# The last stage of a routed-expert block: one of the two weightings per token goes from VectorE to ScalarE

**Trace summary.** How to read it: one execution, slowest core, us unless ns; L and a number is a source line. 1 busy time by engine, 2 the same in 40 slices (tenths; PEclk the granted TensorE clock), 3 DMA queues, 4 the chain that set the end, 5 groups by cost and what they waited for, 6 DMA issues and landing times.

```text
span 2534.4 us, 64610 instructions
## 1 busy us (share of the span) xinstructions
PE 2146.2 (85%) x19438; PEld 1778.7 (70%) x19439; DVE 1756.9 (69%) x4852; ACT 1059.5 (42%) x2481; POOL 1509.9 (60%) x1835
## 2 busy tenths in 40 slices
PE   4539999999999999999999999999995999999950
PEld 3427777777777777777777777777774888899950
DVE  3446787778777777777787777778774444455558
ACT  0004444444444444444444444444442545555530
POOL 0233666666666666666666666666664656566640
PEclk9769999999999999999999999999997999999985
DMA  7891000000000000000000000000004565411136
GB/s 168 201 192 42 16 16 16 20 12 12 13 15 18 14 12 12 12 11 16 9 9 11 11 13 12 9 11 10 11 14 149 166 186 156 141 39 32 32 78 194
DMA packets 182305, 133.69 MB, mean 53 GB/s; under 512 B 42986, under 2 KB 161413, under 8 KB 182276
## 3 DMA queue, kind: packets, MB, share of 16 engines
q10 hardware_dynamic: 89760, 62.00, 10.3%
q1 hardware_dynamic: 55908, 59.26, 7.8%
q0 software_dynamic: 36608, 12.07, 2.6%
HBM read 79.67 MB, written 68.51 MB: 58 GB/s over the span
## 4 chain that ended last, share of the span: by engine, by line
PE 58%; DVE 18%; issue 8%; POOL 4%; ACT 3%; DMA 3%; SPq 2%; ACTq 2%; DVEq 1%; POOLq 0%
PE ps L573 14%; PE ps L787 7%; PE ps L582 6%; PE ps L635 6%; PE ps L794 6%; PE ps L650 4%; PE ps L616 3%; PE ps L594 3%; ACT big L835 3%; PE ps L643 2%; PE ps L585 2%; DMA big<-slots_x 2%; DVE rc L1310 2%; DVE sums L1301 2%; POOL rs L1011 2%
## 5 line engine op out<-in xcount | busy, mean ns | idle before, releaser
L573 PE MATMUL ps<-qm,wide 128*82 128x164 f32 x4096 | 668.3, 306 | 13.7 <-DVE qm L1344 10.5
L573 PEld LDWEIGHTS ps<-qm,wide 128*82 128x82 f32 x4096 | 551.2, 152 | 37.3 <-issue 22.5
L835 ACT ACTIVATE big<-ps 82x656 f32<-82x656 f32 x512 | 364.7, 712 | 412.6 <-PE ps L573 408.0
L1224 DVE TENSOR_REDUCE mx<-ps 82x4 f32<-82x656 f32 x512 | 411.8, 835 | 61.0 <-PE ps L616 49.2
L1046 POOL DMA_INDIRECT slots_x<-x,scu x256 | 366.8, 1433 | 101.5 <-issue 101.5
L1098 POOL DMA_INDIRECT choice_y<-big,eu x228 | 264.2, 1159 | 187.6 <-DVE big L1485 86.0
L941 ACT ACTIVATE big<-ps,b1c 128x128 f32<-128x128 f32 x912 | 261.1, 368 | 243.7 <-PE ps L787 160.8
L1065 POOL TENSOR_TENSOR qk<-wide 128x656 f32<-128x656 f32 x64 | 143.5, 2242 | 273.8 <-DVE wide L1322 273.8
L787 PE MATMUL ps<-big,wide 128*128 128x128 f32 x1824 | 255.6, 284 | 20.2 <-ACT big L941 17.1
L787 PEld LDWEIGHTS ps<-big,wide 128*128 128x128 f32 x1824 | 230.4, 194 | 30.9 <-ACT big L941 27.0
L794 PE MATMUL ps<-wide,big 128*128 x1824 | 250.7, 281 | 0.3
(11 more groups left out here) (178 smaller groups left out, 3432.8 us busy)
## 6 DMA issues: line engine op xcount, KB each, us to landing
wide<-in_w SPq DMA_DIRECT2D x128, 256.0 KB
slots_x<-zeros ACTq DMA_DIRECT2D x4, 5289.0 KB, 54.3
big<-slots_x ACTq DMA_DIRECT2D x228, 64.5 KB
choice_y<-zeros ACTq DMA_DIRECT2D x32, 328.0 KB
store<-in_x SPq DMA_DIRECT2D x64, 108.0 KB
big<-choice_y ACTq DMA_DIRECT2D x16, 320.0 KB
wide<-choice_y ACTq DMA_DIRECT2D x16, 320.0 KB
slots_x<-x,scu POOLq DMA_INDIRECT x256, 3.7
```

Source lines behind the costliest of these rows:

```text
L573: ins = pe.matmul(bank(p, j, HALF, g * N, (g + 1) * N), keys[p][:, j, g, s * HALF:(s + 1) * HALF], qm[p][:, g, :], start=True, stop=True)
L835: act.activation(pT[p][:, s, 4 * half:4 * half + 4, :].rearrange("p (b g) n -> p b (g n)", b=2), R[p][0:HALF, 2 * half:2 * half + 2, 0:2 * ...
L1224: dve.tensor_reduce(mx[p][:, s, :].rearrange("p (g j r) -> p j g r", g=2, j=4)[:, b:b + 2, :, HD], R[p][0:HALF, b:b + 2, 0:2 * N].rearrang ...
```

**Starting point.**

| what | value |
|---|---|
| time, median of 3 runs | 2530.06 us |
| the profiled execution's own time | 2536.24 us |
| its span in the trace | 2534.4 us |
| first weighting of the last stage starts | 2456.1 us |
| last weighting of the last stage ends | 2531.4 us |
| VectorE busy, whole span | 1756.9 us (69%) |
| ScalarE busy, whole span | 1059.5 us (42%) |

**Reference program.**

```python
# x: what the layers before have summed up; y: the results of the experts, 128 numbers each
ys = y[ef, posc] * (gf * keep)[:, None]                  # two rows per token, each times its gate
moe_out = ys.reshape(T, TOP_K, H).sum(axis=1).reshape(B, S, H)
return x + moe_out
...
h = h + _L0_ffn_ref(_layernorm(h, axis=-1), ...)
```

**Modification.** ScalarE multiplies the first row of each token by its gate into `tmpd`, in four operations a step. VectorE's first four operations take the second row, its gate and the residual into `fin`; in place of its other four, one operation over 82 x 512 adds `tmpd` to `fin`. ScalarE still issues the loads, now between its weightings: three loads stand ahead of the loop, and the load of a buffer is issued after the weighting of the next step, when VectorE has finished the buffer. A new semaphore, `first_scaled`, tells VectorE that ScalarE's weightings of a step are done.

```diff
+        first_scaled = sem("first_scaled")
...
             y = choice_y.rearrange("(t q k) c -> q t k c", q=HALF, k=2)
-            with act.Fori(0, B // 8) as it:
+
+            def load_choices(p, tile):
+                for q0, q1 in PARTS:
+                    act.dma_start(yl[p][q0:q1, :, :, :], y[q0:q1, bass.ds(tile, 4)]).then_inc(yl_in[p], 16)
+
+            def scale_first(it, p):
+                act.wait_ge(yl_in[p], it * 32 + 32)
+                for t in range(4):
+                    ins = act.activation(tmpd[p][:, t, :], yl[p][:, t, 0, :], ACT.Identity,
+                                         scale=gate[:, bass.ds(it * 32 + (8 * p + 2 * t), 1)])
+                ins.then_inc(first_scaled, 1)
+
+            act.wait_ge(gate_done, 1)
+            for p in range(BUFS - 1):
+                load_choices(p, 4 * p)
+            with act.Fori(0, B // 8 - 1) as it:
                 for p in range(BUFS):
-                    act.wait_ge(fin_ready, it * BUFS + (p + 1))
-                    for q0, q1 in PARTS:
-                        act.dma_start(yl[p][q0:q1, :, :, :], y[q0:q1, bass.ds(it * 16 + 4 * p, 4)]).then_inc(yl_in[p], 16)
+                    scale_first(it, p)
+                    act.wait_ge(fin_ready, it * BUFS + (p + BUFS))
+                    load_choices((p + BUFS - 1) % BUFS, it * 16 + 4 * (p + BUFS - 1))
+            last = B // 8 - 1
+            for p in range(BUFS):
+                scale_first(last, p)
+                if p == 0:
+                    act.wait_ge(fin_ready, last * BUFS + BUFS)
+                    load_choices(BUFS - 1, last * 16 + 4 * (BUFS - 1))
...
                     dve.wait_ge(yl_in[p], it * 32 + 32)
                     dve.wait_ge(fin_out[p], it * 32 + 32)
                     for t in range(4):
-                        ins = dve.scalar_tensor_tensor(tmpd[p][:, t, :], yl[p][:, t, 0, :],
-                                                       gate[:, bass.ds(it * 32 + (8 * p + 2 * t), 1)],
+                        ins = dve.scalar_tensor_tensor(fin[p][:, t, :], yl[p][:, t, 1, :],
+                                                       gate[:, bass.ds(it * 32 + (8 * p + 2 * t + 1), 1)],
                                                        resid[:, bass.ds(it * 16 + (4 * p + t), 1), :].rearrange("p o c -> p (o c)"),
                                                        ALU.mult, ALU.add)
                     ins.then_inc(fin_step, 1)
                     dve.wait_ge(fin_step, it * BUFS + (p + 1))
-                    for t in range(4):
-                        ins = dve.scalar_tensor_tensor(fin[p][:, t, :], yl[p][:, t, 1, :],
-                                                       gate[:, bass.ds(it * 32 + (8 * p + 2 * t + 1), 1)], tmpd[p][:, t, :],
-                                                       ALU.mult, ALU.add)
-                    ins.then_inc(fin_ready, 1)
+                    dve.wait_ge(first_scaled, it * BUFS + (p + 1))
+                    dve.tensor_tensor(fin[p][:, :, :], fin[p][:, :, :], tmpd[p][:, :, :], ALU.add).then_inc(fin_ready, 1)
```

**Outcome.** Run time went down by 0.72%.

The changed kernel takes 2511.23 us (median of 4 runs, from 2507.61 to 2522.15); the kernel before, 2534.68 us in the same comparison (median of 4, from 2529.89 to 2540.70). The ratio is 0.9928, with a 95% interval from 0.9904 to 0.9952: faster by 0.7%, or some 18 us (12 to 24 us); the two medians by themselves lie 23.5 us apart, which is inside that interval.

What follows compares the result with a forecast made beforehand. VectorE was taken to pace the last stage at 1.9 us a step, with ScalarE and transfers close behind. About 2.0 us a step saves 32 x 0.36 us = 11.5 us, giving 2518.5 us, between 2512 and 2528 us.

Steps and rivals of the forecast that it cites:

- VectorE paces the stage: Last stage: VectorE's two groups of four operations follow 0.15 us apart, 2.36 us a step; loads and stores keep up.
- one step's saving is 0.46 us on VectorE, 14.7 us in all: Last stage: first group and wait 1.28 us plus an addition of about 0.62 us, 1.9 us a step over 32 steps.
- three close limits: Last stage: VectorE 1.9 us, ScalarE 1.95 us, transfers 1.8 us a step; expected about 2.0 us, 11.5 us saved.
- the two other limits: Last stage: ScalarE at 1.95 us and transfers at 1.8 us a step come close to setting the pace.
- The limit of the transfers: Last stage: 0.50 MB a step at 279 GB/s at most, or 1.8 us a step.
- The outcome held most likely: Whole kernel: a change within 0.5%, chance 0.53; faster by over 0.5% got 0.42, slower 0.05.
- no gain would come if ScalarE's weightings did not overlap: Last stage, strongest way to no gain: ScalarE needs 4 x 0.4 + 0.77 = 2.37 us a step, time about 2530 us.
- fewer loads ahead might land late: Last stage: near the transfer limit loads take longer to land; with ScalarE's weightings not overlapping too, 2533 us.

**Why the prediction was right, and where it was too cautious.**

**The main cause.** VectorE sets the pace of the last stage before and after the change, and its step became shorter: the stage went from 75.5 us to 59.2 us (32 steps, from 2.36 to 1.85 us each). The whole kernel went from 2534.68 to 2511.23 us (ratio 0.9928, interval 0.9904 to 0.9952). VectorE works on a step in two groups of operations, and the change took the gate out of the second group and made one addition of its four operations. What each part was worth is shown by kernels that differ from the changed one in VectorE's second group alone (one trace each):

| VectorE's second group in a step | stage | less than the line above |
|---|---|---|
| kernel before: four operations of 128 numbers, gate addressed by a register | 75.5 us | |
| four operations, gate at a fixed address | 71.2 us | 4.3 us |
| four plain additions, no gate | 64.0 us | 7.2 us |
| one addition of 512 numbers (the change) | 59.2 us | 4.8 us |

The second line differs from the kernel before also in ScalarE's work and the order of the loads; its 4.3 us is mostly the idle time between the groups, 32 x (0.15 - 0.03) = 3.8 us. With the number 1.0 in place of the gate the multiply and add took 0.282 us, as the plain addition did, and the stage 63.6 us; with a gate it took 0.343 us. So the largest part, 7.2 us, is what the gate cost as an operand of VectorE, and not the multiplication.

**That VectorE paces the stage: right before the change, and still so after it.** Before, VectorE was busy 23.33 of 25 us in the middle of the stage and waited for a load only ahead of the first step. After, with the addition cut to a quarter the stage fell from 59.2 to 56.2 us, and with it cut into four it rose to 64.0 us.

**That one step's saving is 0.46 us on VectorE, 14.7 us in all: right in mechanism, a little small.** The forecast kept VectorE's first four operations and the wait behind them at 1.28 us and took 0.62 us for the addition, from a copy of as many numbers. The addition holds the engine for 0.61 us, but that it came so close is partly luck: it lasts 0.687 us, longer than the copy, and the next operation starts 0.08 us before it is over. The first group and its wait take 1.16 us: with a gate addressed by a register behind the wait it was 1.28 us, with one at a fixed address 1.17 us. A step is 1.77 us, and every fourth one 1.96 us at the end of the loop's body, a cost that the forecast did not have.

**That three close limits make it 2.0 us a step and save only 11.5 us: this is the step that was too cautious.** The stage measured 1.85 us a step. The forecast's 2.0 us was 1.28 and 0.62 us of VectorE and 0.10 us because ScalarE and the transfers were thought nearly as slow. Measured were 1.16 and 0.61 us, 0.04 us for the loop's end (seven times 0.19 us over 32 steps) and 0.04 us for all else. So the shorter wait between the groups is 0.12 us of the 0.15 us, and the margin for the two other limits, 0.06 us too large, covers the loop's end. ScalarE was put at 1.95 us a step, 1.2 us of weightings plus 0.77 us of issues. Four weightings did take 1.28 us, but the queue issues the transfers while weightings are still running: in the first steps of a kernel with VectorE's addition cut to a quarter, where the loads had already landed, ScalarE needed 1.45 us for a step. So it was not the limit here. The limit of the transfers was forecast well, 279 GB/s and 1.8 us a step: with the addition cut to a quarter they ran at 281 GB/s, a share of 1.03, and the stage took 56.2 us, 1.76 us a step, some of it the loop's end. That is just below VectorE's 1.85 us, so it cost next to nothing in the changed kernel.

**The number.** The forecast was 2518.5 us, from 2512 to 2528 us, counted from 2530.06 us. The median of 2511.23 us lies 0.8 us under that range. Less the 16.3 us of the stage, 2530.06 us would be 2513.8 us, inside it; by the measured ratio it would be 2511.8 us, with the interval 2505.8 to 2517.9 us. On which side of the edge the median fell is chance, since the runs scatter from 2507.61 to 2522.15 us; that the gain came out near the upper end of what was forecast is not. The outcome held most likely, a change within 0.5% (0.53), did not come; faster by more, given 0.42, did, with an interval that reaches down to 0.5%.

**That no gain would come if ScalarE's weightings did not overlap: it did not happen.** Each lasts 0.386 us at the median, near the 0.4 us that was feared, but four take 1.28 us and not 1.6 us. The Trainium skill, in "ScalarE: Activation LUTs", section "What ACT_TABLE_LOAD costs", gives 186 ns plus 0.833 ns a number, 93 ns more for each operand read by address, and says that neighbours overlap by about 93 ns. For 128 numbers and one such operand an estimate from these figures is 386 ns; the median in the trace is 386 ns, so it agrees. Four in 1.28 us start every (1280 - 386) / 3 = 298 ns, so the overlap here is 88 ns.

**That fewer loads ahead might land late: hardly in this kernel, but the order of the loads decided the outcome.** After the first step VectorE waited only 0.5 us for loads in all. With the load issued in the same step instead of one behind (and four loads instead of three ahead of the loop), ScalarE stood in its queue until VectorE was done, a step took 3.17 us in one chain, and the kernel took 2554.96 us, 1.0% slower than before (interval 0.8 to 1.3%).

**What to carry to other kernels.**

When an engine is the limit, price each of its small operations by its operands as well as its size: here a factor read from memory for each partition made an operation of 128 numbers 0.06 us longer, and taking it out of VectorE's second group was worth more (7.2 us of the stage) than merging four operations into one (4.8 us). An engine that both computes and issues transfers should not wait in its queue for the result of the step that it has just fed, which made this stage 97.9 us instead of 59.2 us; issue the transfer one step behind. Before putting an engine's idle time down to a load, look whether another engine that waits for the same load has already begun: with VectorE's addition cut to a quarter, ScalarE had done so 0.41 to 0.82 us earlier at six of the loop's seven ends, and VectorE was held by the loop's end. Before adding up the times of two kinds of work on one engine, look whether the queue issues transfers while earlier operations still run.

**What the runs showed of the hardware that was not expected.**

- On VectorE a multiply and add of 82 x 128 float32 with a number in the instruction lasts 282 ns, the same as a plain addition; with a factor read from on-chip memory per partition 343 ns, whether the address is fixed or comes from a register.
- An operation addressed by a register right behind a wait started 0.15 us after the group that it waited for; one with a fixed address, 0.03 us after.
- One addition of 512 numbers lasts 0.687 us and holds the engine 0.61 us; four of 128 numbers hold it 0.82 us. The Trainium skill, in "VectorE: DVE Perf Modes", section "The TRN2 errata — SBUF-src ops pay a fixed extra latency per instruction", gives (N + 151) / 0.96 ns for such an addition, 691 ns for 512 numbers; the trace agrees within 1%. It advises operations of 512 numbers or more, which here was worth 0.21 us a step.
- At the end of the loop's body VectorE's next step began 0.80 us after the second group of the last step had begun, whether that group was one addition of 512 numbers (0.61 us elsewhere in the loop) or one of 128 (0.30 us elsewhere); with four of 128 (0.82 us anyway) nothing of it could be seen. So it looks like a fixed time of some 0.80 us that longer work hides. In the kernel before, whose second group was addressed by registers, the loop's end added some 0.08 us to 1.06 us. What the time consists of is not shown.
- ScalarE's queue issued two transfers (0.32 and 0.26 us) while weightings ran: four weightings of 1.28 us and both issues took 1.45 us.
